# A graph network's second edge pass: squares moved from GpSimd to ScalarE and VectorE, node sums in two column tiles

### Which function is being tuned?

```python
def _bn(h, g, b):
    m = h.mean(0)
    v = ((h - m) ** 2).mean(0)
    return (h - m) * jax.lax.rsqrt(v + EPS) * g + b

def _lrelu(h):
    return jnp.where(h > 0, h, SLOPE * h)          # SLOPE = 0.1
row, col = (edge_index[0], edge_index[1])
h = jnp.concatenate([x[row], edge_attr], axis=1)   # 64 features per edge
h = _lrelu(_bn(h, m1_g1, m1_b1) @ m1_w1 + m1_c1)
h = _lrelu(_bn(h, m1_g2, m1_b2) @ m1_w2 + m1_c2)   # the second edge pass
h = _bn(h, m1_g3, m1_b3) @ m1_w3 + m1_c3
agg = jax.ops.segment_sum(h, col, num_segments=x.shape[0])
...
```

### What does the change do?

- GpSimd does nothing in the pass. ScalarE squares z2 (`square`), and VectorE adds the squares to `sq_sum` (`add_squares`).
- The constant row comes from TensorE: it is cut into three bfloat16 rows, and a bfloat16 product of `ones` and `c2` starts each of the four blocks in PSUM before the weight product. VectorE's `add_const` and the tile `zc` are gone.
- ScalarE writes a tenth of the product (`scale`), and VectorE takes the larger of the product and its tenth (`positive`), one pair later than before.
- The node sums of a pair's units alternate block by block, unit 0 on output partitions 0 to 63 and unit 1 on 64 to 127, and are signalled together.
- VectorE's order becomes: `positive` of the pair before, addition of unit 0 of the pair two back, one-hot of this pair, addition of unit 1 and the squares of the pair two back.

```diff
@@ -490,7 +490,7 @@
                                      stop=(k == len(pieces) - 1 and (j == TJ - 1 or not narrow)))
             return last
 
-        def add_windows(v, bank, rows, i, u, added, narrow):
+        def add_windows(v, bank, rows, i, u, added, narrow, lo=0):
 
 
             for j in range(adds(narrow)):
@@ -499,7 +499,7 @@
                 if not (isinstance(t, int) and t == 0):
                     v.wait_ge(added, i * BU + u if narrow else t)
                 w = acc[0:rows, bass.ds(n0, W if narrow else P)]
-                v.tensor_tensor(w, w, bank[0:rows, 0:W] if narrow else bank[0:rows, j * P:(j + 1) * P],
+                v.tensor_tensor(w, w, bank[lo:lo + rows, 0:W] if narrow else bank[lo:lo + rows, j * P:(j + 1) * P],
                                 ALU.add).then_inc(added, 1)
 
         def gather_loop(pool, table, rows_of, idx, idx_in, gathered, rows_free):
@@ -1505,17 +1505,17 @@
         with ExitStack() as own:
             z1 = local(own, "z1", [P, 2, U])
             w2d = local(own, "w2d", [P, P])
-            ones = local(own, "ones", [65, P])
-            c2 = local(own, "c2", [P, 64])
-            zc = local(own, "zc", [P, 2, TJ, 2, 64])
+            ones = local(own, "ones", [P, P], BF16)
+            c2_cut = local(own, "c2_cut", [65, 3, 64], BF16)
+            c2_left = local(own, "c2_left", [65, 64])
+            c2 = local(own, "c2", [P, 2, 64], BF16)
+            tenth = local(own, "tenth", [P, 2, 2 * TJ * 64])
             z2 = local(own, "z2", [P, 2, TJ, 2, 64])
-            z2_sq = local(own, "z2_sq", [P, 2 * TJ * 64])
+            z2_sq = local(own, "z2_sq", [P, 2, 2 * TJ * 64])
             oh = local(own, "oh", [P, 2, 2 * TJ, P])
             z1_in = sems("z1_in")
-            (hots, z_done, z_copied, z2_done, squared, sq_added, summed, added, set_up, c2_spread,
-             sq_cleared) = [sem(s) for s in (
-                 "hots", "z_done", "z_copied", "z2_done", "squared", "sq_added", "summed", "added", "set_up",
-                 "c2_spread", "sq_cleared")]
+            (hots, z_done, scaled, z2_done, squared, sq_added, summed, added, set_up) = [sem(s) for s in (
+                "hots", "z_done", "scaled", "z2_done", "squared", "sq_added", "summed", "added", "set_up")]
             with nc.Block() as block:
                 @block.sync
                 def _(sp):
@@ -1529,48 +1529,45 @@
                 @block.tensor
                 def _(pe):
                     pe.wait_ge(set_up, 1)
-                    pe.matmul(ps[6][:, 0:64], ones[64:65, :], m1w[1][64:65, :], start=True, stop=True).then_inc(c2_spread, 1)
 
                     def program(narrow):
                         def sums(i, k):
                             wait_pairs(pe, z2_done, i, k)
                             wait_pairs(pe, hots, i, k)
                             wait_pairs(pe, added, i, k, 2, 2 * adds(narrow))
-                            for h in range(2):
-                                window_products(pe, ps[2 + 2 * k + h], 64, lambda j: [z2[:, k, j, h, :]],
-                                                oh[:, k, h * TJ:(h + 1) * TJ], narrow).then_inc(summed, 1)
+                            for j in range(TJ):
+                                for h in range(2):
+                                    hot = oh[:, k, h * TJ + j, 0:W] if narrow else oh[:, k, h * TJ + j, :]
+                                    c = slice(0, W) if narrow else slice(j * P, (j + 1) * P)
+                                    last = pe.matmul(ps[2 + 2 * k + h][h * 64:(h + 1) * 64, c], z2[:, k, j, h, :], hot,
+                                                     start=(j == 0 or not narrow), stop=(j == TJ - 1 or not narrow))
+                            last.then_inc(summed, 2)
 
                         def second(i, k):
-                            wait_pairs(pe, z_copied, i, k, 2)
+                            wait_pairs(pe, z2_done, i, k, 2)
                             pe.wait_ge(z1_in[k], (i + 1) * 32)
                             for j in range(TJ):
+                                pe.matmul(ps[k][:, j * P:(j + 1) * P], ones[:], c2[:].rearrange("p h f -> p (h f)"), start=True, stop=False)
                                 last = pe.matmul(ps[k][:, j * P:(j + 1) * P], z1[:, k, j * P:(j + 1) * P],
-                                                 w2d[:], start=True, stop=True)
+                                                 w2d[:], start=False, stop=True)
                             last.then_inc(z_done, 1)
                         pair, drain = staged(((second, 0), (sums, 1)), bu=BU // 2)
                         flow(pe, pair, tail=drain, bu=BU // 2)
                     split(pe, program)
 
-                @block.gpsimd
-                def _(pool):
-                    pool.memset(sq_sum, 0.0).then_inc(sq_cleared, 1)
-                    pool.wait_ge(sq_cleared, 1)
-
-                    def square(i, k, last_pair=False):
-                        wait_pairs(pool, z2_done, i, k)
-                        wait_pairs(pool, sq_added, i, k, 1)
-                        z = z2[:, k].rearrange("p j h f -> p (j h f)")
-                        pool.tensor_tensor(z2_sq[:], z, z, ALU.mult).then_inc(squared, 1)
-                        wait_pairs(pool, squared, i, k)
-                        if not last_pair:
-                            pool.tensor_tensor(sq_sum, sq_sum, z2_sq[:], ALU.add).then_inc(sq_added, 1)
-                            return
-
-                        view = [t.rearrange("p (j h f) -> p j h f", j=TJ, h=2) for t in (sq_sum, z2_sq[:])]
-                        pool.tensor_tensor(view[0][:, :, 0, :], view[0][:, :, 0, :], view[1][:, :, 0, :], ALU.add)
-                        pool.tensor_tensor(view[0][0:LAST, 0, 1, :], view[0][0:LAST, 0, 1, :],
-                                           view[1][0:LAST, 0, 1, :], ALU.add).then_inc(sq_added, 1)
-                    flow(pool, square, last=lambda i, k: square(i, k, last_pair=(k == 1)), bu=BU // 2)
+                @block.scalar
+                def _(a):
+                    def scale(i, k):
+                        wait_pairs(a, z_done, i, k)
+                        wait_pairs(a, z2_done, i, k, 2)
+                        a.activation(tenth[:, k], ps[k][:, :], ACT.Copy, scale=0.1).then_inc(scaled, 1)
+
+                    def square(i, k):
+                        wait_pairs(a, z2_done, i, k)
+                        wait_pairs(a, sq_added, i, k, 2)
+                        a.activation(z2_sq[:, k], z2[:, k].rearrange("p j h f -> p (j h f)"), ACT.Square).then_inc(squared, 1)
+                    pair, drain = staged(((scale, 0), (square, 1)), bu=BU // 2)
+                    flow(a, pair, tail=drain, bu=BU // 2)
 
                 @block.vector
                 def _(v):
@@ -1578,18 +1575,18 @@
                     step(v.memset(w2d[:], 0.0))
                     step(v.tensor_copy(w2d[0:64, 0:64], m1w[1][0:64, :]))
                     step(v.tensor_copy(w2d[64:P, 64:P], m1w[1][0:64, :]))
+                    step(v.memset(sq_sum, 0.0))
+                    step(v.memset(c2[:], 0.0))
+                    row, left = m1w[1][64:65, :], c2_left[64:65, :]
+                    for n in range(3):
+                        cut = c2_cut[64:65, n, :]
+                        step(v.tensor_copy(cut, row if n == 0 else left))
+                        if n < 2:
+                            step(v.tensor_tensor(left, row if n == 0 else left, cut, ALU.subtract))
+                        step(v.tensor_copy(c2[n * 32:n * 32 + 1], cut.unsqueeze(1).broadcast_to([1, 2, 64])))
                     v.memset(ones[:], 1.0).then_inc(set_up, 1)
-                    v.wait_ge(c2_spread, 1)
-                    step(v.tensor_copy(c2[:], ps[6][:, 0:64]))
 
                     def program(narrow):
-                        def add_const(i, k):
-                            wait_pairs(v, z_done, i, k)
-                            wait_pairs(v, z2_done, i, k, 2)
-                            v.tensor_tensor(zc[:, k].rearrange("p j h f -> p (j h) f"),
-                                            ps[k][:, :].rearrange("p (a f) -> p a f", f=64),
-                                            c2[:].unsqueeze(1).broadcast_to([P, 2 * TJ, 64]), ALU.add).then_inc(z_copied, 1)
-
                         def hot(i, k):
                             wait_pairs(v, summed, i, k, 2, 2)
                             t = (i * BU + 2 * k) * TJ
@@ -1604,19 +1601,40 @@
                             last.then_inc(hots, 1)
 
                         def positive(i, k):
-                            wait_pairs(v, z_copied, i, k)
+                            wait_pairs(v, scaled, i, k)
                             wait_pairs(v, summed, i, k, 2, 2)
                             wait_pairs(v, squared, i, k, 2)
-                            lrelu(v, z2[:, k].rearrange("p j h f -> p (j h f)"),
-                                  zc[:, k].rearrange("p j h f -> p (j h f)")).then_inc(z2_done, 1)
-
```

(34 more changed lines are left out.)

### Where does the old version spend its time?

One profiled execution on the slowest core, in us unless ns is written; L12 is line 12 of the kernel. 1 busy time (PEld: TensorE's weight loads), 2 busy tenths in 40 slices (PEclk: granted clock), 3 DMA queues, 4 the chain that ended last, 5 costly groups with the idle time before them and its releaser, 6 DMA issues. The chain is left out here.

```text
span 10098.4 us, 185167 instructions
## 1 busy us (share of the span) xinstructions
PE 8366.4 (83%) x44721; PEld 4569.6 (45%) x44721; DVE 7297.1 (72%) x16727; ACT 2126.9 (21%) x5635; POOL 6774.5 (67%) x6446
## 2 busy tenths in 40 slices
PE   5888888886999999869999997666588888888888
PEld 3333333333444444534444444554155555555556
DVE  4666666666666666555555556887699999999996
ACT  1222222220000000001111110000244444444442
POOL 2777777774777777547777775775176666676663
PEclk9888888887999999879999999998688888888887
DMA  3222222223222222223333333221111111111111
GB/s 79 67 67 67 66 68 67 67 67 38 42 41 41 41 41 40 29 49 70 68 72 69 70 70 64 73 73 50 21 32 31 31 31 31 31 31 31 31 31 22
DMA packets 680821, 506.54 MB, mean 50 GB/s; under 512 B 376556, under 2 KB 519213, under 8 KB 680622
## 3 DMA queue, kind: packets, MB, share of 16 engines
q1 hardware_dynamic: 457710, 404.30, 15.0%
q0 software_dynamic: 192512, 99.64, 7.7%
q10 hardware_dynamic: 30528, 1.74, 0.2%
HBM read 436.89 MB, written 68.10 MB: 50 GB/s over the span
## 5 line engine op out<-in xcount | busy, mean ns | idle before, releaser
L515 POOL DMA_INDIRECT rows<-h_table,idx x3328 | 3492.1, 1049 | 1467.2 <-issue 895.1
L1322 POOL DMA_INDIRECT rows<-h_table,idx x1344 | 1353.2, 1007 | 634.3 <-issue 403.2
L953 POOL DMA_INDIRECT rows<-h_table,idx x1344 | 1382.3, 1029 | 508.9 <-issue 392.0
L1338 PE MATMUL banks<-big 128*128 128x512 bf16 x6300 | 1418.0, 380 | 74.3 <-DVE chosen L1452 55.8
L1865 PE MATMUL banks<-w2m,hid 128*128 128x384 f32 x3328 | 1385.3, 568 | 93.3 <-ACT hid L1822 91.0
L975 PE MATMUL banks<-big 128*128 128x512 bf16 x6300 | 1420.3, 380 | 0.0
L1338 PEld LDWEIGHTS banks<-big 128*128 128x128 bf16 x6300 | 603.2, 98 | 878.5 <-issue 213.6
L1865 PEld LDWEIGHTS banks<-w2m,hid 128*128 128x128 f32 x3328 | 712.8, 225 | 536.4 <-issue 191.4
L975 PEld LDWEIGHTS banks<-big 128*128 128x128 bf16 x6300 | 597.8, 99 | 689.3 <-issue 4.2
L488 PE MATMUL banks<-h_nm,ab_prod 128*128 128x64 f32 x3328 | 480.4, 290 | 509.8 <-DVE msg L1952 506.7
L806 DVE TENSOR_TENSOR_SCAN run<-keep,run,banks 32x512 f32<-32x512 f32 x415 | 525.5, 1266 | 490.3 <-PE banks L721 489.8
(11 more groups left out here) (256 smaller groups left out, 11756.8 us busy)
## 6 DMA issues: line engine op xcount, KB each, us to landing
rows<-h_table,idx POOLq DMA_INDIRECT x6016, 2.4
dst_b<-in_dst_row SPq DMA_DIRECT2D x416, 128.0 KB
z<-z_dram SPq DMA_DIRECT2D x416, 128.0 KB, 2.6
dist<-in_dist SPq DMA_DIRECT2D x416, 128.0 KB
feat<-in_eaT SPq DMA_DIRECT2D x752, 64.0 KB
z_dram<-z SPq DMA_DIRECT2D x336, 128.0 KB, 2.3
keep<-keep_dram SPq DMA_DIRECT2D x416, 64.0 KB
by_edge<-in_eaT SPq DMA_DIRECT2D x416, 64.0 KB
```

The costliest lines, as they stand in the source:

```text
L515: pool.indirect_dma_start(out=rows_of(u, j), out_offset=None, in_=table, in_offset=bass.IndirectOffsetOnAxis(ap=idx[:, u // 2, (u % 2) * T ...
L953: pool.indirect_dma_start(out=rows[:, u, j, :], out_offset=None, in_=h1_table, in_offset=bass.IndirectOffsetOnAxis(ap=idx[:, u // 2, (u % ...
L1322: pool.indirect_dma_start(out=rows[:, u // 2, j, u % 2, :], out_offset=None, in_=h_table, in_offset=bass.IndirectOffsetOnAxis(ap=idx[:, u ...
L1338: last = pe.matmul(ps[4][:, :], table[:, k, g * P:(g + 1) * P], masks[:, g, :], start=(g == 0 and k == 0), stop=(g == GROUPS - 1 and k == 2))
```

### What were the times without the change?

| | |
|---|---|
| time, median of 3 runs | 10115.98 us (10113.9 to 10117.27) |
| time of the profiled execution | 10100.2 us |
| its span, first to last instruction | 10098.4 us |
| busy over the whole span | PE 83%, VectorE (DVE) 72%, GpSimd (POOL) 67%, ScalarE (ACT) 21% |
| first and last leaky-ReLU input (L1589) of the pass | 6254.4 and 6992.8 us after the span's start |
| pairs in the pass | 208 |
| busy from 6262 to 6992 us (730 us) | PE 454.59, weight loads (PEld) 402.89, DVE 649.97, ACT 0.00, POOL 514.28 us |
| granted TensorE clock in that stretch | 1.00 of full speed |

### What did the forecast say?

VectorE was taken as the bound, with TensorE nearly equal: 2.55 us a pair against 3.58, 1.03 us saved on 208 pairs, 214 us, less 2 us set-up, gives 9904 us; range 9855 to 9965 us.

### What happened to the run time?

Run time went down by 1.8%.

The kernel after takes 9932.88 us (median of 4 runs, 9931.92 to 9936.87), the kernel before 10114.94 us beside it: a ratio of 0.982, 95% interval 0.9803 to 0.9837, 182 us less. From the first product of the pass to VectorE's first instruction of the next stage, the pass took 749.0 us before (6252.27 to 7001.28) and 570.6 us after (6263.97 to 6834.52): 178 us of the 182. The two profiled executions differ by less, 168 us in span, because the one of before had reached its first product 11.7 us sooner, 10.6 us of which it gained in code that is the same in both kernels.

The account below looks back on a forecast made before the run.

Parts of the forecast that it names:

- VectorE bounds the pass, and its 128x512 operations fall to about 0.69 us: In the pass, VectorE sets the pace; with GpSimd silent every 128x512 VectorE operation takes about 0.69 us.
- A pair costs VectorE 3 x 0.61 + 0.42 us, plus 0.2 us of idle time, 2.45 us: VectorE's pair: three long operations at 0.61 us, two additions of 0.21 us, some 0.2 us idle, partly hidden: 2.45 us.
- The 0.61 us spacing of back-to-back operations: VectorE timeline: operations start 0.61 us apart, so each 128x512 operation was taken to cost that much.
- Alternating hides part of the gaps: VectorE's order in the pass: alternating hides part of the 0.2 us idle time before and between additions.
- TensorE becomes nearly equal, and waiting between the two is likely: TensorE in the pass: 2.1 to 2.8 us a pair, nearly equal to VectorE, so some waiting between them is likely.
- The 2.30 us for TensorE's work before: Kernel before: TensorE's two groups filled 2.30 us of each 3.58 us pair.
- The 0.1 us that the forecast added for such waiting: Pair time in the pass: raised from VectorE's 2.45 us to 2.55 us, with waiting between VectorE and TensorE likely.
- ScalarE might reload its table at each change of function: ScalarE alternating copy and square: two 1.28 us loads a pair, 4.0 us a pair, kernel 10200 us; slower given 0.03.

### Why the prediction held in its direction and range, and where its sum was off

**The main cause is that GpSimd no longer holds VectorE up.** With GpSimd's square and addition left out of the kernel before, and nothing else moved, the pass fell from 749 to 636 us: 113 of the 178 us that the whole change takes from it. With the same two operations put back into the kernel after, on a tile that nobody reads, the pass rose from 571 to 656 us. With GpSimd as a mere filler of memory, its fills busy for 1.90 us of each 2.70 us pair, it stayed at 571 us. What holds VectorE is GpSimd reading tensors while VectorE wants two operands from SBUF: with GpSimd's work put back, the one-hot and the addition of squares took 910 and 1270 ns instead of 692 and 680, and the larger-of, with one operand in PSUM, its 692 ns as before.

The Trainium skill says the same in "SBUF — State Buffer", section "SBUF: two separate sides": the pair of ports that VectorE and GpSimd share is an exclusive lock, held for a whole instruction, and a VectorE instruction with two SBUF inputs needs it only against a GpSimd instruction that reads SBUF. The runs agree: with two SBUF inputs the addition of squares ended 0.54 us after GpSimd's square, at 1.27 us instead of 0.68, the larger-of kept 0.69 us under a GpSimd addition, and the fills cost nothing.

**The remaining 65 us lie in VectorE's idle time, and which part of the change removes it is not settled.** Once GpSimd is silent, the kernel before leaves VectorE idle for 0.81 us a pair, the kernel after for 0.36 us; its busy time, 2.22 against 2.35 us, works the other way. Excluded by a run each are the column tiles (undone: 570.4 us), the alternation of additions and one-hot (undone: 571.0 us), and the place of the additions (last: 570.0 us). Moving VectorE's stages by one pair in the kernel before without GpSimd's work brought 9 of the 65 us (626.9 us). Left are the constant on TensorE, the tenth on ScalarE, squares of an earlier pair in place of this pair's constant on VectorE, and the single signal for both units' sums. Each changes what VectorE waits for; none of them was tried alone.

What the traces do show is where the time goes: VectorE's queue, which hands it its operations one after the other, is nearly full in the kernel after. Ahead of every addition it loads the addition's window from a table. With the register operations and the waits, its rows take 1.66 us a pair (17.5 operations, 6290 to 6790 us), with short breaks of some 0.05 us between them. Breaks of over 0.1 us leave only 0.19 of the 2.70 us a pair. The kernel before without GpSimd's work has as much queue work (17.6 operations, 1.63 us), but breaks of 0.65 us in its 3.03 us. This fits that none of the three orders tried in the kernel after moved the 2.70 us, while leaving the table loads out did: with them left out, the pass fell from 571.0 to 536.5 us.

Point by point:

- *VectorE bounds the pass, and its 128x512 operations fall to about 0.69 us.* Right: the one-hot took 692 ns, the larger-of 692 and the squares 680. But more than these operations it is VectorE's queue that fills the pair, and the prediction did not count it.
- *A pair costs VectorE 3 x 0.61 + 0.42 us, plus 0.2 us of idle time, 2.45 us.* This term was too small by 0.25 us. The 0.61 us spacing of back-to-back operations was read off a run of long ones. Ahead of a gap, where an operation counts with its full 0.69 us, and behind the squares it does not hold (squares to larger-of 0.71 us from start to start), so the busy time is 451.4 / 192.5 = 2.345 us instead of 2.25; and the idle time is 0.36 us, not 0.2. The idle time of before, 0.39 us, was taken as something that would shrink; it should have been asked what the engine's waits hide. While GpSimd holds the engine, the queue loads the windows of the additions ahead: in the kernel before it was through with the first addition of a pair some 1.15 us before that addition began, without GpSimd's work 0.19 us. Without the wait the loads lie open: 0.81 us of idle time in the run that took away nothing else, and 0.06 us in the one that put GpSimd's work back.
- *Alternating hides part of the gaps.* Wrong, by the run with the additions side by side: idle time 0.47 instead of 0.36 us, but the same 2.70 us a pair, as the one-hot then starts 0.60 us after the larger-of.
- *TensorE becomes nearly equal, and waiting between the two is likely.* The 2.30 us for TensorE's work before counts overlapping records twice (454.59 / 204 = 2.23 us). The sizes of after were right (the product with its four bfloat16 parts took 1.50 us, from 6602.37 to 6603.87, and the sums 0.69 us), the consequence was not: with the sums put back to their old form TensorE was busy for 495.7 of 520 us, and the pass did not change. The 0.1 us that the forecast added for such waiting covers part of VectorE's queue gaps instead, which is luck. The Trainium skill's "TensorEngine Tiling (Array Packing)", section "Performance Considerations", warns that tiling speeds up TensorE but not the emptying of PSUM; the runs fit that: the sums went from 1.14 to 0.69 us a pair for nothing, since VectorE, which empties these banks among its other work, set the pace with and without the tiles.
- *ScalarE might reload its table at each change of function.* It did not: the trace of the kernel after has one table load in all, at line 416 and outside the pass, the operations took 597 and 626 ns, and ScalarE was busy for 225.8 of 520 us.
- In all, 2.70 us against 2.55 us a pair makes (2.70 - 2.55) x 208 = 31 us, about the 29 us between the 9933 us measured and the 9904 us forecast.

The squares' addition cost VectorE an operation that it had not had before. The constant moved to TensorE paid for it: VectorE has three long operations and two additions a pair in both kernels.

### What carries over to other kernels?

Where VectorE and GpSimd work side by side, look in the timeline for VectorE operations of one size with two durations; if the long ones end a fixed time after a GpSimd operation, the excess is what GpSimd's tensor reads cost, and taking them off GpSimd removes it. A VectorE operation with an operand in PSUM was not held here; moving an operand there as a remedy was not tried. Do not book the whole excess as gain: while VectorE is held, its queue loads registers and works through waits, and that work lies open afterwards (here 0.96 us a pair came off the two held operations and 0.55 us off the pair). So add up the queue's own rows for a pair beside the engine's. Undo the parts one by one: two of the parts of this change, the column tiles and the alternation, gave nothing.

### What was not expected of the hardware?

Each addition with a place from a table costs VectorE's queue about 0.6 us, as much as a 128x512 operation takes on the engine. The queue's own rows for the load of the kernel after, 6290 to 6790 us (times, ns min/median/max):

```profile
L498 DVEq FUSED_REGOPS  x739: 65/190/190, 6290.2 to 6788.9; - x185
L498 DVEq TENSOR_LOAD <-first x370: 302/304/310, 6289.9 to 6788.6; - x185
L498 DVEq SEQ_ASSERT  x370: 23/23/23, 6290.5 to 6789.2; - x185
```

A load of 0.304 us, register operations of 0.065 to 0.190 us and a check of the bounds stand ahead of an addition of 0.21 us. Where the loads were left out, the gaps ahead of the additions fell from 0.44 us a pair (80.9 us in 185.5 pairs) to 0.03 us (6.8 in 196.5).

GpSimd's square of one tile with itself held VectorE just as its addition of two tiles did (0.54 us from its end to VectorE's). And TensorE at 95% busy (495.7 of 520 us) was still no bound.
